# Routed layers that take their blocks by a page list made on the chip, the first 21 after three of four dispatch rounds

### What does this kernel compute?

```python
x = x + 0.5 * _L0_ffn_ref(_layernorm(x), ...)   # experts choose tokens
x = x + _L0_attn_ref(_layernorm(x), ...)        # recurrent
x = x + 0.5 * _L0_ffn_ref(_layernorm(x), ...)
x = x + 0.5 * _L1_ffn_ref(_layernorm(x), ...)   # routed
x = x + _L1_attn_ref(_layernorm(x), ...)        # mLSTM
x = x + 0.5 * _L1_ffn_ref(_layernorm(x), ...)   # routed

def _L1_ffn_ref(x, w_gate, w_g, w_u, w_d):      # E = 8 experts, K = 2, M = 176
    scores = x @ w_gate
    topk_scores, topk_idx = jax.lax.top_k(scores, K)
    topk_probs = jax.nn.softmax(topk_scores, axis=-1)
    gating = jnp.sum(one_hot(topk_idx, E) * topk_probs[..., None], axis=-2)
    hidden = silu(einsum('bsd,edm->ebsm', x, w_g)) * einsum('bsd,edm->ebsm', x, w_u)
    expert_out = einsum('ebsm,emd->ebsd', hidden, w_d)
    return einsum('bse,ebsd->bsd', gating, expert_out)
```

### What was edited?

Behind the "page" step of the third round VectorE and TensorE make a list of the pages (`arrange`, `arrange_sums`): those that are full come first, the open and unused ones last. SyncE reads each block's row from this list into one of four registers and loads from there. Blocks 0 to 20 wait for the scatters of rounds 0 to 2 alone, block 21 for those of the last round. In the first routed layer the weight loads no longer wait for the end of the layer before, three of the four weight tensors are split in its drain, and the up-projection weights are centred and split between the third and the fourth round.

```diff
+    EARLY = ROUNDS - 1
+    FULL = -(-(NT * P * EARLY // ROUNDS - PAIRS * (P - 1)) // P)   # 21
+    def arrange_sums(self, pe):
+        d = self.dispatch
+        pe.wait_ge(self.arranged, self.ARRANGED * self.run + 4)
+        pe.matmul(self.pplace[:, 0:1], d.upper[:, :], self.page_open[:, 0:1], start=True, stop=True)
+        pe.matmul(self.pplace[:, 1:2], d.ones[:, :], self.page_open[:, 0:1], start=True, stop=True).then_inc(self.arranged, 1)
+        pe.wait_ge(self.arranged, self.ARRANGED * self.run + 11)
+        pe.matmul(self.pplace[:, P:2 * P], self.page_number[:, :], self.page_place[:, :], start=True,
+                  stop=True).then_inc(self.arranged, 1)
...
# Top2.tensor (Top2.scalar likewise, ahead of gate_exp)
         for r in range(self.CHOSEN_AHEAD[self.run], self.ROUNDS):
+            if r == self.EARLY:
+                self.arrange_sums(pe)
+                if not self.run:
+                    for e in range(E):
+                        centre_up(e)
             self.rank(pe, r)
-        if not self.run:
-            for e in range(E):
-                centre_up(e)
...
+    def arrange(self, dve):
...
+        dve.tensor_copy(self.page_number[:, :], k.to_broadcast([P, P]))
+        dve.tensor_scalar(col(0), k, 1.0, None, ALU.add)
+        dve.tensor_scalar(col(1), alloc, k, None, ALU.is_le)
+        dve.scalar_tensor_tensor(out=free, in0=nb, scalar=float(P), in1=n, op0=ALU.mult, op1=ALU.subtract)
+        link(dve.scalar_tensor_tensor(out=page, in0=d, scalar=1.0 / P, in1=nb, op0=ALU.mult, op1=ALU.add))
+        link(dve.scalar_tensor_tensor(out=free, in0=page, scalar=col(0), in1=free, op0=ALU.is_equal, op1=ALU.mult))
+        link(dve.tensor_reduce(col(2), free, AX.X, ALU.add))
...
+        dve.tensor_scalar(self.page_place[:, :], sh.iota_tok[:, 0:P], col(4), col(6), ALU.subtract,
+                          ALU.is_equal).then_inc(self.arranged, 1)
...
+        dve.tensor_scalar(self.row_of[:, :], self.pplace[:, P:2 * P], float(P), None, ALU.mult).then_inc(self.arranged, 1)
...
# Top2.vector
+            if (r, part) == (self.EARLY, "choose"):
+                self.arrange(dve)
+            if (r, part) == (self.EARLY, "choose") and not self.run:
+                for e in range(E):
+                    dve.wait_ge(sh.weights_hi, w.ups_from() + e + 1)
+                    dve.tensor_tensor(w.up_lo[:, e, :], self.pw[e % 2][:, 0:self.UP], w.up_hi[:, e, :].bitcast(F32),
+                                      ALU.subtract).then_inc(sh.weights_lo, 1)
             (self.choose_whole if part == "choose" else self.page)(dve, r)
...
# Top2.sync
-        sp.wait_ge(self.sent, 16 * NT * (self.run + 1))
+        sp.wait_ge(self.arranged, self.ARRANGED * (self.run + 1))
+        sp.wait_ge(self.sent, 16 * self.RT * self.EARLY * (self.run + 1))
...
+            if j == self.FULL:
+                sp.wait_ge(self.sent_last, 16 * self.RT * (self.run + 1))
+            row = self.row_regs[j % self.PLACES]
+            sp.load(row, self.row_of[0:1, j:j + 1])
+            at = sp.snap(row, min_val=0, max_val=(self.NBLK - 1) * P)
...
-            sp.dma_start(self.xs[:, m, :], d.region[self.run][bass.ds(P * (self.RING * i + u), P), :]).then_inc(self.xs_in[m], 16)
+            sp.dma_start(self.xs[:, m, :], d.region[self.run][bass.ds(at, P), :]).then_inc(self.xs_in[m], 16)
...
# Choice.ahead_scalar, the drain of the layer before
         if n == 3:
             self.after.gate_exp(act, 1)
+            self.after.w.split_parts(act)
# Choice.ahead_vector
         if n == 4:
+            self.after.w.split.rest(dve)
             self.after.page(dve, 1)
```

More of the change, by code:

```diff
@@ L403 @@
     YR = 8
+    EARLY = ROUNDS - 1
+    FULL = -(-(NT * P * EARLY // ROUNDS - PAIRS * (P - 1)) // P)
+    ARRANGED = 13
+    PLACES = 4
     def __init__(self, sh, tag, w, dispatch, mem):
@@ L419, in __init__ @@
         self.pg = f("paging", [P, 10, G])
+        self.open_pages, self.page_cols = f("open_pages", [P, 2, G]), f("page_cols", [P, 7])
+        self.page_open = f("page_open", [P, 2], BF16)
+        self.page_place, self.page_number = f("page_place", [P, P], BF16), f("page_number", [P, P], BF16)
+        self.row_of = f("row_of_block", [P, P], I32)
+        self.row_regs = None
         self.big = mem.at
@@ L435, in __init__ @@
         self.chosen, self.ranked = s("chosen"), s("ranked")
-        self.slot_done, self.sent = s("slot_done"), s("sent")
+        self.slot_done, self.sent, self.sent_last = s("slot_done"), s("sent"), s("sent_last_round")
+        self.arranged, self.pplace = s("page_order_steps"), bk[5]
         self.xs_in = [s(f"xs_in{i}") for i in range(self.RING)]
@@ L547, in centre_up @@
             if e >= 2:
-                pe.wait_ge(sh.weights_lo, w.split.splits - E + e - 1)
+                pe.wait_ge(sh.weights_lo, w.ups_from() + e - 1)
             pe.matmul(self.pw[e % 2][:, 0:self.UP], w.centre[:, :], w.up[:, e, :], start=True, stop=True).then_inc(w.centred, 1)
@@ L641, in scalar @@
         for r in range(self.CHOSEN_AHEAD[self.run], self.ROUNDS):
+            if r == self.EARLY and not self.run:
+                for e in range(E):
+                    act.wait_ge(w.centred, e + 2)
+                    act.activation(w.up_hi[:, e, :], self.pw[e % 2][:, 0:self.UP], ACT.Copy).then_inc(self.sh.weights_hi, 1)
             self.gate_exp(act, r)
[L643 to L647, removed]
         def xhi(i, u):
@@ L809, in page, with link @@
         dve.tensor_copy(self.slot[:, r * RT:(r + 1) * RT], self.slotf[:, :]).then_inc(self.slot_done, 1)
+    def arrange(self, dve):
+        sh, r = self.sh, self.EARLY
+        n, nb, d, alloc = self.n[:, r, :], self.nb[:, r, :], self.d1[:, r, :], self.alloc[:, r, :]
+        free, page = self.open_pages[:, 0, :], self.open_pages[:, 1, :]
+        col = lambda c: self.page_cols[:, c:c + 1]
+        k, cum, total = sh.iota_part[:, 0:1], self.pplace[:, 0:1], self.pplace[:, 1:2]
+        done = [self.ARRANGED * self.run]
+        def link(ins):
+            done[0] += 1
+            ins.then_inc(self.arranged, 1)
+            dve.wait_ge(self.arranged, done[0])
+        dve.tensor_copy(self.page_number[:, :], k.to_broadcast([P, P]))
[5 more added lines that the diff above has]
+        link(dve.tensor_reduce(col(2), free, AX.X, ALU.add))
+        dve.scalar_tensor_tensor(out=col(3), in0=col(2), scalar=1.0, in1=col(1), op0=ALU.min, op1=ALU.max)
+        dve.scalar_tensor_tensor(out=self.page_open[:, 0:1], in0=col(2), scalar=1.0, in1=col(1), op0=ALU.min,
+                                 op1=ALU.max).then_inc(self.arranged, 1)
+        done[0] += 2
+        dve.wait_ge(self.arranged, done[0])
+        link(dve.scalar_tensor_tensor(out=col(4), in0=cum, scalar=-1.0, in1=k, op0=ALU.mult, op1=ALU.add))
+        link(dve.scalar_tensor_tensor(out=col(5), in0=col(4), scalar=-2.0, in1=k, op0=ALU.mult, op1=ALU.add))
+        link(dve.scalar_tensor_tensor(out=col(5), in0=total, scalar=-1.0, in1=col(5), op0=ALU.mult, op1=ALU.add))
+        link(dve.tensor_scalar(col(5), col(5), float(P), None, ALU.add))
+        link(dve.tensor_tensor(col(6), col(5), col(3), ALU.mult))
+        dve.tensor_scalar(self.page_place[:, :], sh.iota_tok[:, 0:P], col(4), col(6), ALU.subtract,
+                          ALU.is_equal).then_inc(self.arranged, 1)
+        done[0] += 2
+        dve.wait_ge(self.arranged, done[0])
+        dve.tensor_scalar(self.row_of[:, :], self.pplace[:, P:2 * P], float(P), None, ALU.mult).then_inc(self.arranged, 1)
+        assert done[0] + 1 == self.ARRANGED * (self.run + 1), done
@@ L813, in vector @@
         for r, part in self.ORDERS[self.run][self.PARTS_AHEAD[self.run]:]:
-            (self.choose_whole if part == "choose" else self.page)(dve, r)
[L815 to L820, removed]
+            if (r, part) == (self.EARLY, "choose"):
+                self.arrange(dve)
+            if (r, part) == (self.EARLY, "choose") and not self.run:
+                for e in range(E):
+                    dve.wait_ge(sh.weights_hi, w.ups_from() + e + 1)
+                    dve.tensor_tensor(w.up_lo[:, e, :], self.pw[e % 2][:, 0:self.UP], w.up_hi[:, e, :].bitcast(F32),
+                                      ALU.subtract).then_inc(sh.weights_lo, 1)
+            (self.choose_whole if part == "choose" else self.page)(dve, r)
         assert self.k == self.begun(1) - 1, (self.k, self.begun(1))
@@ L874, in send_rows @@
             pool.indirect_dma_start(d.region[self.run], bass.IndirectOffsetOnAxis(ap=self.slot[:, t:t + 1], axis=0),
-                                    self.sh.rows[:, t, :], None).then_inc(self.sent, 16)
+                                    self.sh.rows[:, t, :], None).then_inc(self.sent_last if r == self.EARLY else self.sent, 16)
     def gpsimd(self, pool):
@@ L908, in sync @@
         self.w.split.once(sp, self.w.sync)
-        self.w.split.ready(sp)
-        sp.wait_ge(self.sent, 16 * NT * (self.run + 1))
-        def load(i, u):
-            m = u % self.RING
+        self.w.ready(sp)
```

(48 more changed lines are left out.)

### What does the profiler show before the change?

The page is one execution under the profiler, slowest core; times in us unless marked ns, Lnnn a source line. Parts: engine busy times, 40 slices in busy tenths (PEclk is TensorE's granted clock), DMA queues, the critical chain, the costliest instruction groups (busy, mean ns, idle before and its releaser), DMA issues.

```text
span 1728.6 us, 38821 instructions
## 1 busy us (share of the span) xinstructions
PE 1445.9 (84%) x10263; PEld 1328.4 (77%) x10263; DVE 1316.7 (76%) x3995; ACT 1052.0 (61%) x2639; POOL 1074.2 (62%) x1708
## 2 busy tenths in 40 slices
PE   8799999789958999997429999686999971099996
PEld 8589999677747999997418999685888860089996
DVE  7789999789987888887746777544788885267775
ACT  4588888545426888884126766485777730066664
POOL 7538887777743355433774666541688877746665
PEclk9899999899967999998569999856889885599998
DMA  6111010750001100100412222122222201122210
GB/s 195 50 38 32 31 36 14 179 123 1 0 2 55 39 32 32 36 8 5 151 50 63 64 65 52 39 75 76 82 79 74 78 15 47 52 63 65 63 53 10
DMA packets 93268, 96.20 MB, mean 56 GB/s; under 512 B 12073, under 2 KB 75710, under 8 KB 92577
## 3 DMA queue, kind: packets, MB, share of 16 engines
q1 hardware_dynamic: 83168, 76.70, 15.3%
q0 software_dynamic: 9920, 17.35, 3.0%
HBM read 63.75 MB, written 33.78 MB: 56 GB/s over the span
## 4 chain that ended last, share of the span: by engine, by line
PE 66%; DVE 11%; issue 9%; POOL 8%; ACT 4%; DMA 1%; DVEq 0%; POOLq 0%; ACTq 0%; SPq 0%
PE banks L600 6%; POOL rt_rows L874 5%; PE banks L589 4%; PE banks L1222 4%; PE banks L1209 4%; PE banks L580 4%; PE banks L581 3%; PE banks L582 3%; PE banks L1210 3%; PE banks L1211 3%; PE banks L1224 3%; PE banks L1223 3%; PE banks L1244 3%; PE banks L601 2%; PE banks L1194 2%
## 5 line engine op out<-in xcount | busy, mean ns | idle before, releaser
L1467 DVE TENSOR_TENSOR choice_hlo<-choice_h,choice_hhi 128x512 fp32r<-128x512 f32 x256 | 178.0, 736 | 23.2 <-ACT choice_hhi L1320 22.3
L1312 ACT ACTIVATE choice_h<-banks 128x512 f32<-128x512 f32 x256 | 152.4, 600 | 60.4 <-PE banks L1211 49.6
L833 DVE SCALAR_TENSOR_TENSOR top_h<-top_silu,top_xs,banks 128x176 f32<-128x176 f32 x364 | 128.5, 395 | 56.2 <-ACT top_silu L658 56.2
L874 POOL DMA_INDIRECT rt_rows<-X,top_slot x128 | 128.3, 1003 | 45.6 <-issue 37.2
L658 ACT ACTIVATE top_silu<-banks,top_xs 128x352 f32<-128x352 f32 x182 | 100.8, 554 | 88.3 <-PE banks L582 88.3
L1209 PE MATMUL banks<-choice_xin_hi,ec_w_hi 128*128 128x256 f32 x512 | 146.7, 286 | 4.8 <-ACT choice_xin_lo L1305 3.6
L1222 PE MATMUL banks<-choice_hhi,ec_w_hi 128*128 128x256 f32 x512 | 145.8, 285 | 2.2 <-DVE choice_hlo L1467 2.2
L1320 ACT ACTIVATE choice_hhi<-choice_h 128x512 fp32r<-128x512 f32 x256 | 146.6, 625 | 0.0
L1210 PE MATMUL banks<-choice_xin_lo,ec_w_hi 128*128 128x256 f32 x512 | 144.8, 283 | 0.0
L1211 PE MATMUL banks<-choice_xin_hi,ec_w_lo 128*128 128x256 f32 x512 | 144.6, 282 | 0.0
L1223 PE MATMUL banks<-choice_hlo,ec_w_hi 128*128 128x256 f32 x512 | 142.6, 279 | 0.0
(11 more groups left out here) (327 smaller groups left out, 5339.5 us busy)
## 6 DMA issues: line engine op xcount, KB each, us to landing
choice_token_row<-choice_tokens SPq DMA_DIRECT2D x64, 256.0 KB, 3.1
mlstm_run_row<-mlstm_run SPq DMA_DIRECT2D x32, 512.0 KB, 3.7
rt_rows<-rt_blank SPq DMA_DIRECT2D x2, 6188.0 KB, 37.9
top_xs<-rt_rows SPq DMA_DIRECT2D x182, 68.0 KB, 1.8
X<-in_x SPq DMA_DIRECT2D x8, 512.0 KB, 7.0
ec_stage<-in_ec_w SPq DMA_DIRECT2D x2, 2048.0 KB, 12.0
X<-rt_y SPq DMA_DIRECT2D x8, 512.0 KB, 6.9
rt_rows<-X,top_slot POOLq DMA_INDIRECT x128, 2.3
```

The lines of the kernel that those rows point to most:

```text
L874: pool.indirect_dma_start(d.region[self.run], bass.IndirectOffsetOnAxis(ap=self.slot[:, t:t + 1], axis=0), self.sh.rows[:, t, :], None).th ...
L1467: dve.tensor_tensor(flat(self.hlo), self.h[:, c, :], flat(self.hhi).bitcast(F32), ALU.subtract).then_inc(self.hlo_done, 1)
```

### What were the times without the change?

| | |
|---|---|
| time, median of 3 runs | 1747.68 us (1744.46 to 1749.17) |
| profiled execution: its own time, span | 1730.8 us, 1728.6 us |
| mean granted TensorE clock | 0.883 |
| PE busy | 1445.9 us (84%) |
| DVE busy | 1316.7 us (76%) |
| ACT busy | 1052.0 us (61%) |
| POOL busy | 1074.2 us (62%) |
| POOL scatters of rows (L874) | 128, 1003 ns each, 128.3 us |

### Faster or slower?

Change in run time: -0.41%.

| | before | after |
|---|---|---|
| time, median | 1747.68 us (1741.15 to 1751.25, 7 runs) | 1738.08 us (1734.82 to 1744.06, 7 runs) |
| ratio, 95% interval | 1 | 0.9959 [0.9939, 0.9979] |
| profiled execution: time, span | 1730.8, 1728.6 us | 1738.08, 1735.6 us |

The kernel became 0.4% faster, about 7 us by the ratio (9.6 between the two medians), not the 33 forecast. The profiled execution of before was quicker than each of its seven timed ones. Between the two traces the change seems to lose 7 us, between the timed runs it gains 7.

The account below looks back on a forecast made before the run. The prediction took TensorE's wait for POOL's last 16 sends before each routed layer as the bound; starting 21 blocks after round three gave 1748 - 20 - 13 = 1715 us, range 1702 to 1731.

Parts of the forecast that it names:

- the 33 forecast: Whole kernel: 20 us off before the second routed layer and 13 us before the first, from 1748 to 1715 us.
- The whole 20 us come off: Second routed layer's start: page list done at 1490, before the 16 remaining sends, so their 20.2 us no longer delay blocks.
- hardly a stall: Behind the early start: POOL's round four takes some 20 us, while result buffers and pipeline cover 11 blocks, 23 us.
- eight result buffers last until POOL is free: Behind the early start: eight buffers plus the pipeline's three cover 11 blocks at 2.13 us, 23 us, against POOL's some 20.
- 13 us off: First routed layer's start: VectorE's work ends about 895, TensorE begins near 896 instead of 908.8, 13 us sooner.
- 895 us: First routed layer: VectorE, from 876.1, finishes page list (5), up-projection remainders (8.5) and other remainders (6) at about 895.
- The page list: Ahead of the blocks: 13 short steps with two trips through TensorE, an estimated 5 us from 0.2 us steps.
- the chain that splits the up-projection weights: First routed layer, ahead of the blocks: 8 remainders chained through TensorE and ScalarE, about 1.05 us each, 8.5 us.
- the other remainders: First routed layer, VectorE ahead of its blocks: 8.72 less five of 0.53, so 6 us.
- The way to slower: Block loads: SyncE's address read makes a load cost 2.35 us against 2.13; 182 blocks lose 40 us, about 1755; slower 0.06.
- The forecast's rival: The same slower case: address reads make each load cost 2.35 us, time about 1755 us; chance of slower 0.06.

### Why was the prediction wrong?

The main cause: while POOL issues its indirect scatters (1.26 us apart), SyncE moves in slow steps and ScalarE stands still for microseconds with its input ready, so blocks started in front of the last 16 scatters hardly advance. With those scatters left out the changed kernel took 0.9771 of the time before, 33 us less than with them. Stage by stage its trace is 30 us shorter in their shadow, 14.1 in the first block loop and 16.0 at the start of the second. With them, the early start is worth only 12 us, the difference between the changed kernel (0.9959) and the same kernel made to wait for all rounds (1.0029).

- **"The whole 20 us come off" in the second routed layer, and "hardly a stall" behind the start.** This is the step that failed. The forecast put a block beside the last round at the pipeline's full pace, 2.13 us. In the trace the pages of the second layer came 4.6 to 7.1 us apart, because SyncE moved in steps of 0.70 us (a read of the address mostly 0.69, up to 1.40, where it takes 0.27 later), and ScalarE stood about 5 us in front of an activation whose input was ready, once in each layer. Five blocks got their up-projections in the first layer's 20 us beside the scatters, two in the second's 16. The first layer's loop started 18.1 us earlier than in the kernel made to wait for all rounds, and ended 4.1 us earlier. The reason that the forecast gave for no stall, that eight result buffers last until POOL is free, held: POOL waited 4.59 us for VectorE, 12.47 in the second layer, and not the reverse.

- **"13 us off" in the first layer.** The sum had VectorE done with everything ahead of its blocks at 895 us; it was done at 909.0. The page list took 6.5 us for an estimated 5, 2.0 of them a stall (3.7 in the second layer). The mis-sized term is the chain that splits the up-projection weights: 8.5 us by 1.05 a link, measured 20, from the page list's end at 873.2 to 893.0, with the last three links 2.9, 5.6 and 4.2 apart. In the chain of waits after:

```profile
879.65 2.45 issue
882.10 0.46 ACT t_w L666
882.56 5.15 another core or an unknown queue
887.74 0.46 ACT t_w L666
888.20 3.71 another core or an unknown queue
891.94 0.47 ACT t_w L666
```

The third round's scatters run to 888.3. The slots of the third round, too, were 10 us late (866.7 instead of 857.0): the sum had allowed 6 for the other remainders, which now lie ahead of them, and one stall of VectorE took 5.2. As the fourth round's slots came 21.45 us after POOL had asked for them, its whole 20 us fell behind the first block.

- **The trace of before as the base.** Its execution took 1730.8 us, when the timed ones took 1741 to 1751, and it shows no such stall at all. Profiled again (1741.15 us), the kernel before has a weight chain of 43 us and its first block at 924.8, not 908.8. This was in plain sight: the median stood 17 us over the profiled time. Measured from that start the change does bring the first block loop forward by 15.9 us (its first down-projection at 918.4 instead of 934.3), and then gives 14 back: the loop took 204.2 us where it takes 190.4 in that trace.

- **The net.** The page list, the address reads and the moved weight work cost 5 us when no block starts early (1.0029); the early start returns 12; 7 are left. How the 5 us divide among the three wasn't separated. With the up-projection weights split last the kernel took 0.9943 [0.9923, 0.9963], which can't be told from 0.9959.

- **The way to slower.** The forecast's rival was an address read that makes every load cost 2.35 us. Beside no scatter it doesn't: TensorE stays busy 160.00 of 160 us from 1540 to 1700. Reading 16 addresses ahead gave 0.9931 [0.9906, 0.9956], at most a small gain, and ScalarE took over the wait (11.20 us). So the rival had the right engine and the wrong condition.

What inside a scatter holds the others is partly open. Scatters that moved no rows, 13.06 MB on their queue instead of 17.35 at the same 9920 packets, left the time at 0.9942 [0.9922, 0.9962]: the rows' bytes are not it. The Trainium skill, in "DMA: Bandwidth & Descriptors", section "SWDGE vs HWDGE vs iDMA", says that for a DMA issued from GpSimd its cores compute each descriptor and append it to rings in SBUF before a DMA engine moves anything; the trace agrees in that POOL was as long on an empty scatter as on a full one (0.97 us). The slow steps also outlast POOL's part: SyncE's went on for 4.6 us behind the end of its last scatter. Why this should stop ScalarE and SyncE no run here shows.

One other reason can be ruled out from the trace, late blocks of instructions. The Trainium skill's "Runtime: NRT & Kernel Launch", section "Instruction fetch mechanics", has each sequencer fetch its instructions by a DMA queue of its own in blocks of 16 KiB. The trace shows two instruction queues for all engines, one with 84 packets of 16 KiB and one, unlike that, with 101 of about 8. Neither moved a packet from 903 to 933 us, around ScalarE's wait of 8.72 us, nor from 1490 to 1526, through all of SyncE's slow steps; and of the ten waits that end "remote" in the second trace of the kernel before, only one has such a packet in it. So late blocks do not account for these stalls.

### What carries over to other kernels?

Work moved forward into the shadow of another engine's indirect scatters is worth its full time only if the engines in that shadow keep their pace; look for short waits that end "remote" or in nothing, and for sequencer steps of 0.7 us, before counting on the overlap. A long serial chain between three engines is slow there too (20 us for a forecast of 8.5), but splitting the up-projection weights behind the fourth round instead was not shown to pay: 0.9943 against 0.9959 of the time before, with overlapping intervals. And compare the profiled execution's own time with the median before building a sum on its rows: when it is 1% quicker, the stalls that the usual execution has may be just what it lacks.

### What was not expected of the hardware?

- While POOL issues indirect scatters, and up to 4.6 us behind them, SyncE advances in multiples of 0.70 us a step, and ScalarE and VectorE have idle times of 2 to 11 us (once 18.6, of which some 12 with its input there) that end "remote". They are there in one execution and absent in another of the same kernel: none in the first trace of before, 54.3 us of them in the second. VectorE's long runs of routing steps under the scatters mostly kept their pace of 0.2 us.
- A scatter issued as VectorE subtracts a 3584-wide tile took 4.63 us instead of 0.96. The Trainium skill's "SBUF — State Buffer", section "Who interferes with whom", says that such a two-input operation out of SBUF contends with GpSimd's reads, and the trace after agrees, in two rows of its timeline (DVE, then POOL):

```profile
834.26 3.88 DVE L2573 TENSOR_TENSOR t_mixed<-t_stage,t_mixed 128x3584 fp32r<-128x3584 f32 x1
...
834.35 4.63 POOL L933 DMA_INDIRECT rt_rows<-X,top_slot  x1 [0.30 <-issue]
```
